# Pair products in three slabs of 128 rows, with five vectors held twice and the late layer order changed

### Which function is being tuned?

```python
e = jnp.stack([tbl_0[ids[:, 0]], ..., tbl_25[ids[:, 25]]], axis=1)   # 512 samples, 26 vectors of 128
T = jnp.concatenate([r_dense[:, None, :], e], axis=1)                # 27 vectors a sample
Z = jnp.einsum('bnd,bmd->bnm', T, T)
z = Z[:, iu0, iu1]                                                   # the 351 pairs n < m
h = jnp.concatenate([z, r_dense], axis=1)                            # 479 features
h = jnp.maximum(h @ W_top1 + b_top1, 0.0)                            # 512
h = jnp.maximum(h @ W_top2 + b_top2, 0.0)                            # 256
y = h @ W_top3                                                       # 1
```

### Which lines change?

A gram now has 32 rows: the 27 vectors and five of them a second time (dense and four looked-up ones), so ScalarE writes those five twice. With them an assignment can be found in which all 351 pairs stand in 12 columns of 32 rows, so layer 1 has three slabs of pairs in place of four. `fold` is one copy (12 columns) and two predicated copies (12 and 3 columns) in place of one copy (14) and one predicated copy (13). The order of vectors in `vectors` changes. `h1`, `h2`, `y_sb` and `folded` lie in table buffers that are no longer read. ScalarE does `relu1(0)` and two copies of tile 2 ahead of `move_pairs(1)`, and `move_half(3, 0)` ahead of `relu1(2)`. PE does `turn(3, 2)` and `turn(3, 3)` earlier, both last grams right around the second half of tile 2's layer 1, and the dense part of tile 3 and all of layer 2 of tile 2 behind them. The memset of `gram` is gone.

```diff
--- before.py
+++ after.py
@@ -17,9 +17,8 @@
 QUAD = 32
 GROUPS = TILE // QUADS
 HALF = GROUPS // 2
-HALF_CYCLE = (VECTORS - 1) // 2
-FOLDED = HALF_CYCLE + 1
-SLABS = -(-FOLDED // QUADS)
+SLABS = 3
+FOLDED = SLABS * QUADS
 K1 = SLABS + 1
 CHUNKS1, CHUNKS2 = HIDDEN1 // 128, HIDDEN2 // 128
 
@@ -44,10 +43,51 @@
 ONEHOT_RING = 10
 TABLE_RING = 3
 ROW_TILES = 2
-ORDER = [0] + [f + 1 for f in LOOKED_UP + GATHERED]
-KEPT = 1 + LOOKUPS
 SET = 4
-FIRST_TABLES = [LOOKED_UP[i] for i in LATE] + GATHERED
+FIRST_TABLES = GATHERED + [LOOKED_UP[i] for i in LATE]
+
+
+
+LOOK_COLUMN = [12, 13, 14, 1, 2, 3, 4, 5, 6, 7, 10, 11]
+SET_COLUMN = [15, 19, 23, 8]
+TWICE = [0, 12, 1, 2, 14]
+GRAM_ROWS = list(range(VECTORS)) + TWICE
+assert len(GRAM_ROWS) == QUAD
+ORDER = [0] * VECTORS
+for i, column in enumerate(LOOK_COLUMN):
+    ORDER[column] = LOOKED_UP[i] + 1
+for g, f in enumerate(GATHERED):
+    ORDER[SET_COLUMN[g // SET] + g % SET] = f + 1
+assert sorted(ORDER) == list(range(VECTORS))
+
+
+CHOICES = [(VECTORS - FOLDED, FOLDED), (0, FOLDED), (FOLDED, VECTORS - 2 * FOLDED)]
+LEFT_OUT = [(QUAD - 1, c) for c in range(QUADS - 1, FOLDED, QUADS)]
+
+
+def assign_pairs():
+
+    cells = {}
+    for r, n in enumerate(GRAM_ROWS):
+        for k, (first, width) in enumerate(CHOICES):
+            for c in range(width):
+                if first + c != n and (r, c) not in LEFT_OUT:
+                    cells.setdefault((min(n, first + c), max(n, first + c)), []).append((r, c, k))
+    taken = {}
+
+    def give(pair, seen):
+        for r, c, k in cells[pair]:
+            if (r, c) not in seen:
+                seen.add((r, c))
+                if (r, c) not in taken or give(taken[r, c][0], seen):
+                    taken[r, c] = (pair, k)
+                    return True
+        return False
+
+    for pair in sorted(cells):
+        assert give(pair, set())
+    assert len(taken) == PAIRS
+    return taken
 
 
 def tile_tables(t):
@@ -104,11 +144,11 @@
 KEPT_ALL = KEPT_TILE1 + 2
 
 
-def slab_columns(s):
-    return (FOLDED - s + QUADS - 1) // QUADS
-
-
-def build(nc, dense, ids, lookup_ids, row_ids, tables, stacked, w1, w2, b2, w3, keep_low, y):
+def slab_rows(s):
+    return QUAD - 1 if s == QUADS - 1 else QUAD
+
+
+def build(nc, dense, ids, lookup_ids, row_ids, tables, stacked, w1, w2, b2, w3, choose, y):
     fp32, fp32r, i32 = mybir.dt.float32, mybir.dt.float32r, mybir.dt.int32
     ALU = mybir.AluOpType
     ACT = mybir.ActivationFunctionType
@@ -134,17 +174,21 @@
         onehot = sb("onehot", [TABLE_PARTS, ONEHOT_RING, 2, BATCH], fp32r)
         rows = sb("rows", [TILE, ROW_TILES, len(FIRST_TABLES), DIM])
         dense_t = sb("dense_t", [DIM, BATCH])
-        vectors = sb("vectors", [DIM, BATCH, VECTORS])
-        folded = [sb(f"folded{i}", [128, FOLDED, GROUPS]) for i in range(2)]
+        vectors = sb("vectors", [DIM, BATCH, QUAD])
         pairs = [sb(f"pairs{i}", [128, SLABS, TILE]) for i in range(2)]
-        keep_low_sb = sb("keep_low_sb", [128, FOLDED - 1], i32)
+        choose_sb = sb("choose_sb", [128, 2 * FOLDED], i32)
         w1_sb = sb("w1_sb", [128, K1, HIDDEN1])
         w2_sb = sb("w2_sb", [128, CHUNKS1, HIDDEN2])
         b2_sb = sb("b2_sb", [128, CHUNKS2])
         w3_sb = sb("w3_sb", [128, CHUNKS2])
-        h1 = [sb(f"h1_{i}", [128, CHUNKS1, TILE]) for i in range(2)]
-        h2 = sb("h2", [128, CHUNKS2, TILE])
-        y_sb = sb("y_sb", [1, BATCH])
+
+
+        assert FOLDED * GROUPS <= CHUNKS1 * DIM and TILE == DIM
+        h1 = [table_sb[0][:, i, 0:CHUNKS1, :] for i in range(2)]
+        h2 = table_sb[0][:, 0, CHUNKS1:CHUNKS1 + CHUNKS2, :]
+        y_sb = table_sb[0][0:1, 1, CHUNKS1:2 * CHUNKS1, :].rearrange("p c d -> p (c d)")
+        folded = [table_sb[1][:, i, 0:CHUNKS1, :].rearrange("p c d -> p (c d)")[:, 0:FOLDED * GROUPS]
+                  .rearrange("p (c g) -> p c g", g=GROUPS) for i in range(2)]
 
         turned = [ps(f"turned{i}", [DIM, SET, TILE]) for i in range(2)]
         gram = ps("gram", [128, 2, HALF, 32])
...
@@ -349,7 +392,7 @@
                 for g in range(HALF):
                     for q in range(QUADS):
                         v = vectors[:, t * TILE + q * GROUPS + h * HALF + g, :]
-                        last = pe.matmul(gram[q * QUAD:q * QUAD + VECTORS, h, g, 0:VECTORS], v, v,
+                        last = pe.matmul(gram[q * QUAD:q * QUAD + QUAD, h, g, 0:VECTORS], v, v[:, 0:VECTORS],
                                          start=True, stop=True)
                 last.then_inc(s_gram, 1)
 
@@ -447,7 +490,6 @@
 
             g = NGROUPS - 1
             look(g, 0, 2)
-            pe.wait_ge(s_gram_zero, 1)
             pe.wait_ge(s_kept_act, KEPT_TILE0)
             gram_half(0, 0)
             look(g, 2, 5)
@@ -479,26 +521,25 @@
             layer1_dense(2)
             layer2(1, 0, 2)
             turn(3, 1)
+            turn(3, 2)
             layer1_pairs(2, 0, 2)
-            turn(3, 2)
-            layer1_pairs(2, 2, 4)
             turn(3, 3)
             layer3(1)
             gram_half(LAST, 0)
+            layer1_pairs(2, 2, 4)
+            gram_half(LAST, 1)
             layer1_dense(LAST)
-            layer2(2, 0, 1)
-            gram_half(LAST, 1)
-            layer2(2, 1, 2)
+            layer2(2, 0, 2)
             layers_last()
 
         def set_columns(t, k):
-            a, n = VECTORS - len(tile_tables(t)) + SET * k, len(tile_set(t, k))
+            a, n = SET_COLUMN[k], len(tile_set(t, k))
             return vectors[:, t * TILE:t * TILE + TILE, a:a + n].rearrange("p b v -> p v b")
 
         def move(copy, t, s, q, a, b):
 
-            return copy(pairs[t % 2][s * QUAD:s * QUAD + VECTORS, 0:slab_columns(s), q * GROUPS + a:q * GROUPS + b],
-                        folded[t % 2][q * QUAD:q * QUAD + VECTORS, s:FOLDED:QUADS, a:b])
+            return copy(pairs[t % 2][s * QUAD:s * QUAD + slab_rows(s), :, q * GROUPS + a:q * GROUPS + b],
+                        folded[t % 2][q * QUAD:q * QUAD + slab_rows(s), s:FOLDED:QUADS, a:b])
 
         ACT_MOVES = [(s, q) for s in range(QUADS) for q in (0, 1)]
         DVE_MOVES = [(s, q) for s in range(QUADS) for q in (2, 3)]
...
@@ -521,11 +562,15 @@
 
                 act.wait_ge(s_onehot_read, CHUNKS * (g + 1))
                 for i in LOOK_GROUPS[g]:
-                    act.copy(vectors[:, a:b, 1 + i], bank(i)[:, a:b]).then_inc(s_kept_act, 1)
+                    column = LOOK_COLUMN[i]
+                    if column in TWICE:
+                        act.copy(vectors[:, a:b, VECTORS + TWICE.index(column)], bank(i)[:, a:b])
+                    act.copy(vectors[:, a:b, column], bank(i)[:, a:b]).then_inc(s_kept_act, 1)
 
             def take_dense():
                 act.wait_ge(s_turned, 1)
                 act.copy(dense_t[:], turned[0][:].rearrange("p j b -> p (j b)"))
+                act.copy(vectors[:, :, VECTORS + TWICE.index(0)], turned[0][:].rearrange("p j b -> p (j b)"))
                 act.copy(vectors[:, :, 0], turned[0][:].rearrange("p j b -> p (j b)")).then_inc(s_vec, 1)
 
             def take_set(t, k):
@@ -593,10 +638,10 @@
             take_set(2, 0)
             take_set(2, 1)
             take_kept(6, 2 * TILE, BATCH)
-            move_pairs(1)
             relu1(0)
             take_set(2, 2)
             take_set(2, 3)
+            move_pairs(1)
             act.wait_ge(s_b2, 16)
             relu2(0)
             move_pairs(2)
@@ -606,8 +651,8 @@
             take_set(3, 1)
             take_set(3, 2)
             take_set(3, 3)
+            move_half(3, 0)
             relu1(2)
-            move_half(3, 0)
             move_half(3, 1)
             relu2(2)
             act.wait_ge(s_h2_ps, LAST - 1)
@@ -647,11 +692,14 @@
                     dve.wait_ge(s_pairs_act, t - 1)
                 half = folded[t % 2][:, :, h * HALF:h * HALF + HALF]
                 columns = gram[:, h].rearrange("p g c -> p c g")
-                dve.tensor_copy(half, columns[:, HALF_CYCLE:VECTORS]).then_inc(s_far, 1)
-                dve.wait_ge(s_far, 2 * t + (h + 1))
-                dve.copy_predicated(half[:, 0:HALF_CYCLE],
-                                    keep_low_sb[:].unsqueeze(2).to_broadcast([128, HALF_CYCLE, HALF]),
-                                    columns[:, 0:HALF_CYCLE]).then_inc(s_folded, 1)
+                (a, n), (b, m), (c, k) = CHOICES
+                dve.tensor_copy(half[:, 0:n], columns[:, a:a + n]).then_inc(s_chosen, 1)
+                dve.wait_ge(s_chosen, 2 * (2 * t + h) + 1)
+                dve.copy_predicated(half[:, 0:m], choose_sb[:, 0:m].unsqueeze(2).to_broadcast([128, m, HALF]),
+                                    columns[:, b:b + m]).then_inc(s_chosen, 1)
+                dve.wait_ge(s_chosen, 2 * (2 * t + h) + 2)
+                dve.copy_predicated(half[:, 0:k], choose_sb[:, FOLDED:FOLDED + k].unsqueeze(2).to_broadcast([128, k, HALF]),
+                                    columns[:, c:c + k]).then_inc(s_folded, 1)
 
             def move_pairs(t):
                 if t >= 2:
...
```

(46 more changed lines are left out.)

### Where does the old version spend its time?

How to read it: one execution, slowest core, us unless ns; L and a number is a source line. 1 busy time by engine, 2 the same in 40 slices (tenths; PEclk the granted TensorE clock), 3 DMA queues, 4 the chain that set the end, 5 groups by cost and what they waited for, 6 DMA issues and landing times.

```text
span 113.1 us, 3537 instructions
## 1 busy us (share of the span) xinstructions
PE 101.5 (90%) x1556; PEld 87.2 (77%) x1556; DVE 64.8 (57%) x141; ACT 58.7 (52%) x98; POOL 61.0 (54%) x64
## 2 busy tenths in 40 slices
PE   4999999999999999999999995789999997439992
PEld 4988577888888888889788985777889976429790
DVE  5299979999999999999190218020620025250100
ACT  5033099939849369583229808710495436081031
POOL 2377877777777777787677767777710000000000
PEclk9999999999999999999999999999999999975599
DMA  2889999689499499571112121212210000000000
GB/s 61 244 325 415 363 387 400 210 185 384 143 246 388 128 270 328 152 224 52 52 46 71 54 52 46 74 48 52 57 42 0 0 6 6 0 0 6 0 0 1
DMA packets 7091, 15.61 MB, mean 138 GB/s; under 512 B 2051, under 2 KB 3075, under 8 KB 7076
## 3 DMA queue, kind: packets, MB, share of 16 engines
q1 hardware_dynamic: 5076, 11.32, 29.2%
q0 software_dynamic: 1856, 3.80, 11.3%
q10 hardware_dynamic: 144, 0.26, 0.9%
HBM read 15.38 MB, written 0.00 MB: 136 GB/s over the span
## 4 chain that ended last, share of the span: by engine, by line
PE 36%; POOL 36%; issue 14%; DMA 5%; ACT 5%; DVE 2%; ACTq 0%
POOL rows L275 36%; PE gram L352 9%; PE kept_ps L376 8%; PE kept_ps L389 5%; ACT pairs L500 3%; PE turned L407 3%; DMA ids_all<-ids 3%; PE kept_ps L365 3%; PE kept_ps L407 2%; DMA rows<-table,ids_all 2%; PE turned L293 2%; PE kept_ps L397 1%; PE kept_ps L416 1%; PE gram L416 1%; DVE folded L650 1%
## 5 line engine op out<-in xcount | busy, mean ns | idle before, releaser
L275 POOL DMA_INDIRECT rows<-table,ids_all x58 | 60.3, 1040 | 20.7 <-issue 17.4
L633 DVE TENSOR_SCALAR onehot<-ids_sb,row_ids_sb 125x1024 fp32r<-125x1024 int32 (+2 forms) x56 | 34.2, 657 | 2.2 <-DMA ids_sb<-lookup_ids 2.2
L324 PE MATMUL kept_ps<-onehot,high 125*128 125x512 f32 (+1 forms) x88 | 27.9, 391 | 0.0
L332 PE MATMUL kept_ps<-onehot,low 125*128 125x512 f32 (+1 forms) x88 | 27.4, 385 | 0.2 <-DVE low L641 0.2
L650 DVE COPY folded<-gram 128x224 f32<-128x224 f32 x8 | 3.1, 389 | 31.8 <-PE gram L352 31.8
L534 ACT COPY vectors<-turned 128x512 f32<-128x512 f32 (+1 forms) x16 | 17.5, 1142 | 4.3 <-PE turned L293 4.3
L332 PEld LDWEIGHTS kept_ps<-onehot,low 125*128 125x128 f32 x88 | 16.3, 188 | 4.3 <-DVE low L641 1.7
L524 ACT COPY vectors<-kept_ps 128x512 f32<-128x512 f32 (+3 forms) x16 | 13.4, 972 | 11.9 <-PE kept_ps L332 11.9
L500 ACT COPY pairs<-folded 27x128 f32<-27x128 f32 (+3 forms) x40 | 10.6, 265 | 16.4 <-DVE folded L652 15.9
L324 PEld LDWEIGHTS kept_ps<-onehot,high 125*128 125x128 f32 x88 | 15.7, 188 | 2.3
L518 ACT CAST high<-table_sb 125x2048 fp32r<-125x2048 f32 (+1 forms) x7 | 11.9, 1703 | 9.4 <-DMA table_sb<-stacked 9.4
(11 more groups left out here) (45 smaller groups left out, 58.5 us busy)
## 6 DMA issues: line engine op xcount, KB each, us to landing
table_sb<-stacked SPq DMA_DIRECT2D x12, 512.0 KB, 7.1
ids_sb<-lookup_ids SPq DMA_DIRECT2D x5, 512.0 KB, 4.6
w_sb<-w SPq DMA_DIRECT2D x5, 256.0 KB, 4.2
rows<-table,ids_all POOLq DMA_INDIRECT x58, 4.2
w_sb<-w SPq DMA_DIRECT2D x1, 512.0 KB, 3.5
ids_sb<-lookup_ids ACTq DMA_DIRECT2D x1, 256.0 KB, 4.4
ids_sb<-lookup_ids SPq DMA_DIRECT2D x1, 256.0 KB, 6.2
dense_rows<-dense SPq DMA_DIRECT2D x1, 256.0 KB, 10.2
```

Source lines behind the costliest of these rows:

```text
L275: pool.indirect_dma_start(rows[:, t % ROW_TILES, g, :], None, tables[tile_tables(t)[g]], bass.IndirectOffsetOnAxis(ids_all[:, first_id + g ...
L324: pe.matmul(bank(i)[:, first:], high[slot][:, at, c, :], onehot[:, n % ONEHOT_RING, j, first:], start=(c == 0), stop=False)
L332: last = pe.matmul(bank(i)[:, first:], low[slot][:, at, c, :], onehot[:, n % ONEHOT_RING, j, first:], start=False, stop=(c == CHUNKS - 1))
L633: dve.tensor_scalar(onehot[:, chunk % ONEHOT_RING, 0:n, first:], ids_sb[slot][0:TABLE_PARTS, at:at + n, first:], row_ids_sb[:, c:c + 1], N ...
```

### How fast was the old version?

| what | value |
|---|---|
| median of 3 runs | 114.64 us |
| profiled execution, own time | 114.94 us |
| its span in the trace | 113.1 us |
| PE, PEld busy | 101.5 us (90%), 87.2 us (77%) |
| DVE, ACT, POOL busy | 64.8, 58.7, 61.0 us |
| PE waits: gram (L352) for issue | 2.3 us in 3 waits, longest 1.5 |
| PE waits: last layer 1 (L407) for ACT pairs | 1.9 us, one wait |
| PE waits: layer 2 (L389) for ACT h | 1.7 us, one wait |
| mean of fold's copy and predicated copy on DVE | 389 and 387 ns |
| PEclk in slices 33 to 40 of 40 | 9 9 7 5 5 5 9 9 |

### Faster or slower?

Run time went down by 9.4%.

| kernel | median us | ratio to the kernel before, 95% interval |
|---|---|---|
| before | 114.66 (114.05 to 114.93) | |
| changed | 103.89 (103.44 to 104.21) | 0.9064, 0.9008 to 0.9121 |
| changed, measured again | 104.35 (103.73 to 104.62) | 0.9214, 0.909 to 0.9339 |

A forecast was written before the change was run, and what follows sets the result against it. PE's fixed order of work bounds the kernel, at the end the last tile's chain. Gains 4.4 + 1.5 + 1.5 + 1.0 = 8.4 us, taken as 7.8 after costs: 106.8 us, range 103.5 to 110.5.

The forecast's parts named there:

- The slabs: Layer 1 of each tile: three slabs spare four matmuls of 0.22 us, 0.9 us a tile.
- The wait for relu1(0): Layer 2 of tile 0: the new ScalarE order should remove PE's wait of 1.72 us for h.
- The gather as a bound: Tile 3's first gram: last gather, landing 4.2 us after issue, holds its start at 87; 4.4 us gained, not 5.7.
- wider grams: Grams of all tiles: weights of 32 columns in place of 27 cost an estimated 0.5 us.
- The idle time ahead of the last layer 1: At L407: layer 2 of tile 2 fills fold and move, sparing 1.5 us or more of PE's 1.9 us wait.
- The clock: Last layer 1: four fewer matmuls at halved clock spare 1.5 us; less idle up to 2 us more, half counted.
- The third step of fold: Last tile's chain of gram, fold, move and layer 1: a third fold step adds 0.2 us.
- The issue holes in grams: PE's grams: issue holes, the longest 1.48 us, stay or grow; counted against the gain.
- The way to slower that didn't come: Lookup stage: ScalarE's five extra copies of about 1.1 us, if slower, stall lookups 5.5 us: about 117 us; slower 0.04.

### Why was the prediction right, and where its terms were off?

The main cause: TensorE was the bound nearly everywhere, and the change took three things from it, worth 10.3 us of span (113.1 to 102.8). By the profiles, sixteen matmuls of layer 1 at 0.22 us each are gone (3.6 us, from three slabs of pairs in place of four); PE stands idle 4.0 us less; and the granted clock no longer falls to half in the last layers (2.9 us). That is 10.5 us; less the 0.5 us that gram matmuls with 32 weight columns take more, 10.0 of the 10.3. The forecast was 7.8 us. The traced gain is 2.5 us more: 0.4 us each up to the last tile's first gram and from there to its layer 1, 1.1 us behind that, and 0.6 us that the forecast took off once more for costs which the three stages already hold. (Its sum also doesn't close by 0.1 to 0.2 us: 91.27 less 87 is 4.3 and not 4.4, and 8.4 less 0.7 is 7.7 even with nothing taken off for holes.)

**The slabs.** The prediction counted 0.22 us for each matmul and four a tile. Right: at full clock three slabs alone took 107.42 and 107.79 us, against 112.04 and 112.22 for the kernel before at full clock, 4.5 us less. That is more than the 3.6 us of the matmuls. In the one execution of it that was traced, holes in PE's instruction stream (0.78 and 1.48 us in the last tile's stretch) happened to be gone too; that this holds for the two at full clock isn't shown.

**The wait for relu1(0).** The prediction expected to get back the 1.72 us that PE waited for h of tile 0 (the output of ScalarE's relu1(0)), as PE's work is queued from there on. Right: with only that relu earlier, the last tile's first gram started 1.72 us sooner (89.55 in place of 91.27), and the median was 113.11 us. The whole change pays 0.5 us of it back at the next tile, where relu1(1) still stands behind a move of pairs.

**The gather as a bound.** This step failed. The prediction took the median of 4.2 us that the page of the profile gives from issue to landing and held the last tile's first gram at 87. Behind 70 us, where the table loads are over, gathers land in 2.4 us before and 2.6 after. The last gather of the changed kernel landed at 84.06, and PE took its transposes at 85.45, behind 1.5 us of layer 1. The gram started at 86.51, released by three ScalarE copies in a row (84.06 to 86.46), and PE had stood idle for 0.15 us only: what set its start was still PE's own order of work. By that order the prediction had counted 5.7 us before it cut them to 4.4 for the gather; 4.8 came. The missing 0.9 us are a new wait of 0.53 us one tile earlier and, by an estimate from the 0.5 us that all eight halves of the wider grams cost, 0.4 us for the six ahead. That the stage came out near the forecast is luck.

**The idle time ahead of the last layer 1.** Expected 1.5 us or more of the 1.9 us wait; 0.16 us is left of 1.88. But with the slabs and the early relu in place and the clock up, the kernel without the late orders (PE's order of work from tile 3's second set of transposes on, and ScalarE's last move of pairs ahead of relu1(2)) took, in the two executions that kept the clock, 104.58 and 104.75 us, against 103.44 to 104.62 with them (eight executions, at least four of them on another chip): at full clock the late orders are worth half a microsecond or so in themselves, which these few executions hardly tell from none. The wait is filled with work that otherwise comes ahead of the last gram.

**The clock.** This is the term that was mis-sized. The prediction counted 1.5 us for four matmuls at the halved clock and 1.0 of a possible 2 us for the clock itself, 2.5 us in all. From the start of the last layer 1 to layer 2 the time went from 7.16 to 3.50 us, 3.7 us less. With four slabs and only the orders changed the stretch took 4.30 us, so 2.86 us are the clock and 0.80 the matmuls. The granted clock in the stretch was 0.58 before, near the 1.2 GHz level of the two, and 1.00 (2.4 GHz) after. In the 10.0 us ahead of the last layer 1 PE had been busy for 5.9: there were holes of 0.78 and 1.48 us, then the wait of 1.88, and the clock fell at 100.4, 1.0 us into that wait. The wait there need not bring it down: with the slabs alone, and with slabs and the early relu, it was 2.01 us in the traced executions, with no such hole ahead, and the clock stayed at 1.00. With only the relu of tile 0 earlier the clock fell 1.2 us after the wait was over. Yet a wait alone can go with a fall: with the slabs alone the clock fell at the end of one of 2.19 us earlier in the kernel. Seven filler transposes in that wait made the kernel faster by 1.9 us (112.71 us), but the clock was at 0.50 when they began, so the holes ahead of it seem to bear part of the blame; no run takes them away by themselves. The Trainium skill (TensorE: Matmul & The Clock Gate, "What's actually happening") says that the throttled clock is the default and that activity releases it; the runs agree, as with work of no use the clock was low for 3.4 us in place of 6.8. The kernel before kept a mean clock of 1.0 in 2 of 20 executions, the changed one in 8 of 8, and the kernel before with only the orders of work changed in 4 of 4; the runs without the late orders and without filler, the kernel before among them, did so in 6 of 38. So some 2.5 us of the gain (112.1 against 114.6) are there in most runs and not in all.

**Slabs and orders overlap.** Slabs alone and orders alone take the kernel to 107.92 and 107.22 us, 6.7 and 7.4 us; both together give 10.2. Behind the last tile's first gram PE stood idle for 6.1 us before, for 4.0 with the slabs alone and 2.9 with the orders alone (3.0 with both), and neither of the two traces has the fall of the clock there. That can be won only once.

**What it costs.** The wider grams were put at 0.5 us: PE's busy time in them went from 12.9 to 13.4 us. The third step of fold was put at 0.2 us: from the start of the last fold to the first move it takes 1.04 us in place of 0.84. The issue holes in grams were feared to stay or grow; they went from 2.3 us to 1.5, and a hole of 0.8 us in layer 2 went away.

**The way to slower that didn't come.** ScalarE's five extra copies in the lookup stage were the strongest case against. They just fit: the cast that VectorE needs ended at 31.42, VectorE used it at 31.45, and the first gram started at 50.44 in place of 50.38. Helped by shorter copies: into vectors of 32 words a copy of 128x512 from the transposes took 1.05 us behind 80 us where it took 1.17 with 27 words.

**What places the holes.** They were 0.78 and 1.48 us in the kernel before and nearly the same (0.81 and 1.47) with only relu1(0) earlier, none with slabs alone in that stretch, 0.66 with the orders alone and 0.77 with the whole change, and they come in a gram, with 128 weight loads and matmuls in 1.3 us, or just behind one. The Trainium skill (Runtime: NRT & Kernel Launch, "Instruction fetch mechanics") says that an engine streams its instructions in blocks of 16 KiB over a DMA queue, mostly hidden. The page of the profile has an instruction queue with 12 packets and 0.20 MB, which is 16 to 17 KB a packet, and the traces tie the holes to it. In the kernel before, two of its packets end at 93.24 and 96.84, and the two holes at 94.63 and 98.09. Behind 70 us the seven traces have 18 idle times of PE of 0.2 us or more for issue, and each of the 18 ends 1.2 to 1.6 us after such a packet has ended. That points to PE standing there for its next block of instructions. It is a coincidence in time, found in every case; no run moves the blocks alone. The holes of the changed kernel are shorter, 1.5 us in place of 3.1, and the forecast had feared that they stay or grow.

### What carries over to other kernels?

When one engine is busy for 90% of the span, count what its fixed order waits for and what it computes, and then look at the granted clock row beside the idle time: here 2.9 us of 10.3 were neither work nor waiting. A change that packs the tail of TensorE tighter may give more than the idle time that it fills, and two such changes don't add up, since the clock can be won back only once. Before a transfer is taken for the next bound, read its latency in the window where it matters and not from the page, whose median mixes in the crowded stage. And where an engine waits for nothing that the profile names, look when its instruction packets landed.

### What was not expected of the hardware?

- A kernel with more matmuls was faster: seven transposes in idle time took it from 114.63 to 112.71 us.
- The fall of the clock isn't tied to one place: with the slabs alone one execution lost it in layer 2 of tile 0 (3.57 us in place of 2.02, granted clock 0.54) behind a wait of 2.19 us, and kept it in the last layers behind one of 2.01 us.
- Copies of ScalarE that write at a stride of 32 words took 1.05 us, at a stride of 27 words 1.17 us, for the same 128x512.
- Weight loads took 81 ns with 1 column, 105 with 27, 109 with 32 and 192 with 128: most of a short load doesn't depend on its columns, so rows held twice in a gram cost 4 ns each time.
- Instruction blocks seem to reach PE late where it runs many short matmuls: 18 holes of 0.2 to 1.8 us in seven traces, each ending 1.2 to 1.6 us after a packet of the instruction queue.
- In the kernel before, the clock fell behind idle times of PE of only 0.78 and 1.48 us, 1.0 us into a third.
